# Storing one score row earlier, and separate engine orders for the last steps, in a graph attention and graph convolution kernel

### What does this kernel compute?

```python
# x: (8, 1024, 256), adj: (1024, 1024) of zeros and ones, W and weight: (256, 256)
# first layer (graph attention), with residual and layer norm
h = einsum('bnc,cf->bnf', x, W)
s1 = einsum('bnf,f->bn', h, a1)
s2 = einsum('bnf,f->bn', h, a2)
e = leaky_relu(s1[:, :, None] + s2[:, None, :], negative_slope=0.2) * adj
att = softmax(e, axis=2)
x = layernorm(x + elu(einsum('bij,bjf->bif', att, h) + beta * h))
# second layer (graph convolution), with residual and layer norm
deg = adj.sum(axis=1)
norm_adj = adj * deg_inv_sqrt[:, None] * deg_inv_sqrt[None, :]
support = einsum('bni,io->bno', x, weight)
x = layernorm(x + einsum('nm,bmo->bno', norm_adj, support) + bias)
```

### Which lines change?

The store of the s2 row becomes a function of its own. For batch 1 it is issued right behind the load of adjacency block 4 instead of behind that of block 7; for the later batches store and broadcast stay together. The steps from the last tile on (n = 63 to 71) run through a function `last_step` on GpSimd, ScalarE and VectorE, in which the operations stand in another order, and in which the low half of a scaled tile is made by one operation of VectorE instead of two of GpSimd. The last output pair of batch 6 moves by one step.

```diff
--- before.py
+++ after.py
@@ -187,11 +187,11 @@
         def batch_live(b):
             return 0 <= b < B
 
-        def steps(eng, step):
-
-
-
-            for g in range(-T // 2, (B + 1) * T):
+        def steps(eng, step, first=None, last=None):
+
+
+
+            for g in range(-T // 2 if first is None else first, (B + 1) * T if last is None else last):
                 step(g // T, g // T // 2, g // T % 2, g % T)
 
         def makes_h(b, t):
@@ -237,7 +237,7 @@
                 return b - 1, t - 4
             if b < B and t >= 5 and batch_live(b - 1):
                 return b - 1, t - 5
-            if t == 0 and batch_live(b - 2):
+            if t == (1 if b == B else 0) and batch_live(b - 2):
                 return b - 2, PAIRS - 1
             return None
 
@@ -277,11 +277,14 @@
                     sp.wait_ge(adjT_split[k - 4], 1)
                 sp.dma_start(adjT_raw(k), adjT[k]).then_inc(adjT_in[k], 16)
 
-            def broadcast_s2(b):
+            def store_s2(b):
 
                 sp.wait_ge(s_ready, (b + 1) * T)
                 sp.dma_start(s2_rows_d[b % 2].rearrange("m p -> p m"), s12[:, b % 2, :, 1],
                              allow_slow_non_contiguous=True).then_inc(s2_stored, 16)
+
+            def broadcast_s2(b):
+
                 sp.wait_ge(s2_stored, b * 16)
                 sp.wait_ge(z_ready, b * T)
                 sp.dma_start(s2b[:, :], s2_rows_d[b % 2:b % 2 + 1].rearrange("o m p -> o (m p)").to_broadcast([P, N])
@@ -310,6 +313,7 @@
                     if batch_live(b + 2):
                         load_xT(b + 2, q)
                 if batch_live(b + 1):
+                    store_s2(b + 1)
                     broadcast_s2(b + 1)
                 store_out(b - 1, 0)
                 store_out(b - 1, 1)
@@ -351,6 +355,7 @@
             load_adjT(3)
             load_adjT(6)
             load_adj(4)
+            store_s2(1)
             load_adjT(7)
             load_xT(2, 1)
             load_adj(5)
@@ -403,6 +408,41 @@
             rest_of_early_x(0, 1)
             rest_of_early_x(1, 3)
             rest_of_early_x(1, 1)
+
+            def last_step(b, half, u, t):
+
+                n = b * T + t
+                if out_pair(b, t):
+                    c, q = out_pair(b, t)
+                    m = c * PAIRS + q + 1
+                    two = slice(q % 2 * 2, q % 2 * 2 + 2)
+                    pool.wait_ge(result_ready, m)
+                    pool.wait_ge(ove_done, m)
+                    pool.tensor_tensor(o_rstd[:, two], o_var_eps[:, two], neg_half[:, 0:2],
+                                       ALU.pow).then_inc(orstd_done, 1)
+                    pool.wait_ge(orstd_done, m)
+                    pool.tensor_tensor(o_mean_rstd[:, two], o_mv[:, :, 0], o_rstd[:, two],
+                                       ALU.mult).then_inc(omean_rstd_done, 1)
+                    pool.wait_ge(omean_rstd_done, m + 1)
+                    pool.tensor_tensor(o_shift[:, two], o_mean_rstd[:, two], neg_one[:, :],
+                                       ALU.mult).then_inc(oshift_done, 1)
+                if live(b, t, -1):
+                    k = (n - 1) % SR
+                    one = slice(k, k + 1)
+                    pool.wait_ge(ve_done, n)
+                    pool.tensor_tensor(rstd[:, one], var_eps[:, one], neg_half[:, 0:1], ALU.pow).then_inc(rstd_done, 1)
+                    pool.wait_ge(rstd_done, n)
+                    pool.tensor_scalar(shift[:, one], mv[:, k, 0:1], rstd[:, one], -1.0, ALU.mult,
+                                       ALU.mult).then_inc(shift_done, 1)
+                if live(b, t, -2):
+                    s = slot(u, t, -2)
+                    pool.wait_ge(x1s_split, n - 1)
+                    pool.tensor_tensor(x1[:, s, :], x1[:, s, :], bias_bc[:, :], ALU.add).then_inc(x1b_done, 1)
+                if live(b, t):
+                    s = slot(u, t)
+                    pool.wait_ge(x_in[s // 2], (half + 1) * 16)
+                    pool.wait_ge(elu_done, n + 1)
+                    pool.tensor_tensor(x1[:, s, :], x1[:, s, :], elu[:, :], ALU.subtract).then_inc(r_done, 1)
 
             def step(b, half, u, t):
                 n = b * T + t
@@ -469,7 +509,8 @@
                     rest_of_adjT(2)
                     rest_of_adjT(3)
 
-            steps(pool, step)
+            steps(pool, step, last=NT - 1)
+            steps(pool, last_step, first=NT - 1)
 
 
         @block.scalar
@@ -588,6 +629,43 @@
                 wait(act, (att_half_done, att_done)[i], n + 1)
                 nc.scalar.activation(pt_hi[:, 4 * i:4 * i + 4, :], bank_pt[i][:, :].rearrange(
                     "p (k q) -> p k q", k=4), ACT.Copy).then_inc(pt_rounded, 1)
+
+            def last_step(b, half, u, t):
+
+                n = b * T + t
+                if live(b, t, 1):
+                    round_pt(n, 0)
+                if live(b, t, 3):
+                    make_z(n + 3)
+                if live(b, t, -2):
+                    k, s = (t - 2) % T, slot(u, t, -2)
+                    wait(act, x1s_used, n - 3)
+                    act.wait_ge(x1_ready, n - 1)
+                    nc.scalar.activation(x1s_hi[:, t % 2, :], x1[:, s, :], ACT.Copy,
+                                         scale=dis[:, k:k + 1]).then_inc(x1s_rounded, 1)
+                if live(b, t):
+                    act.wait_ge(att_done, n + 1)
+                    wait(act, r_done, n)
+                    act.wait_ge(x1s_split, n - 2)
+                    k = n % SR
+                    nc.scalar.activation(elu[:, :], bank_att[:, 0:D], ACT.Exp,
+                                         scale=inv_sum[:, k:k + 1]).then_inc(eu_done, 1)
+                    act.wait_ge(eu_done, n + 1)
+                    nc.scalar.activation(elu[:, :], elu[:, :], ACT.Relu, scale=-1.0,
+                                         bias=ones[:, :]).then_inc(em_done, 1)
+                if batch_live(b - 1) and t in (2, 3):
+                    round_gt(b - 1, t - 2)
+                if live(b, t, -1):
+                    k, s = (n - 1) % SR, slot(u, t, -1)
+                    act.wait_ge(shift_done, n)
+                    nc.scalar.activation(x1[:, s, :], x1[:, s, :], ACT.Identity, scale=rstd[:, k:k + 1],
+                                         bias=shift[:, k:k + 1]).then_inc(x1_ready, 1)
+                if live(b, t, 1):
+                    exp_of(n + 1)
+                if out_pair(b, t):
+                    normalize_out(*out_pair(b, t))
+                if live(b, t, 1):
+                    round_pt(n, 1)
 
             def step(b, half, u, t):
                 n = b * T + t
@@ -661,7 +739,8 @@
                 if n == 5:
                     check_adjT(7, 7)
 
-            steps(act, step)
+            steps(act, step, last=NT - 1)
+            steps(act, last_step, first=NT - 1)
 
 
         @block.vector
@@ -819,6 +898,66 @@
                 dve.wait_ge(em_done, n + 1)
                 dve.scalar_tensor_tensor(out=e, in0=bank_att[:, 0:D], scalar=neg_inv[:, k:k + 1],
                                          in1=e, op0=ALU.mult, op1=ALU.min).then_inc(elu_done, 1)
+
+            def last_step(b, half, u, t):
+
+                n = b * T + t
+                out = out_pair(b, t)
+                if live(b, t, -1):
+                    k = (n - 1) % SR
+                    dve.wait_ge(r_done, n)
+                    dve.bn_stats(stats[:, k, :], x1[:, slot(u, t, -1), :]).then_inc(stats_done, 1)
+                if out:
+                    c, q = out
+                    residual(c, q)
+                if batch_live(b - 1) and t in (2, 3):
+                    rest_of_gt(b - 1, t - 2)
+                if live(b, t, 2):
+                    leaky_of(n + 2)
+                if live(b, t, 2):
+                    mask_and_max(n + 2)
+                if live(b, t, -1):
+                    k = (n - 1) % SR
+                    dve.wait_ge(stats_done, n)
+                    dve.bn_aggr(mv[:, k, :], stats[:, k, :]).then_inc(mv_done, 1)
+                if out:
+                    for i in range(2):
+                        s = slot(c % 2, 2 * q + i)
+                        dve.wait_ge(r2_done, c * T + 2 * q + i + 1)
+                        dve.bn_stats(o_stats[:, i, :], x1[:, s, :]).then_inc(ostats_done, 1)
+                if out:
+                    p = c * PAIRS + q
+                    two = slice(q % 2 * 2, q % 2 * 2 + 2)
+                    dve.wait_ge(omean_rstd_done, p + 1)
+                    dve.wait_ge(ostats_done, 2 * p + 2)
+                    for i in range(2):
+                        dve.bn_aggr(o_mv[:, i, :], o_stats[:, i, :]).then_inc(omv_done, 1)
+                if live(b, t, 1):
+                    rest_of_pt(n, 0)
+                if out:
+                    dve.wait_ge(omv_done, 2 * p + 2)
+                    dve.tensor_scalar(o_var_eps[:, two], o_mv[:, :, 1], EPS, None, ALU.add).then_inc(ove_done, 1)
+                if live(b, t, 2):
+                    negate_max(n + 2)
```

(22 more changed lines are left out.)

### What did one profiled run look like?

How to read it: one execution, slowest core, us unless ns; L and a number is a source line. 1 busy time by engine, 2 the same in 40 slices (tenths; PEclk the granted TensorE clock), 3 DMA queues, 4 the chain that set the end, 5 groups by cost and what they waited for, 6 DMA issues and landing times.

```text
span 529.1 us, 10366 instructions
## 1 busy us (share of the span) xinstructions
PE 476.5 (90%) x3358; PEld 435.7 (82%) x3358; DVE 465.0 (88%) x1290; ACT 413.5 (78%) x771; POOL 387.8 (73%) x526
## 2 busy tenths in 40 slices
PE   5756897999899999999999998999999998999963
PEld 4755786999898998989898898979898898889943
DVE  5999976999898989999899998999899988999636
ACT  4868866898689868897789967888789967997642
POOL 4455763986599767996699766997699767877653
PEclk9969998999999999999999999999999999999988
DMA  8671212011132111311122111321232011300112
GB/s 282 273 280 50 81 42 79 21 42 21 61 99 82 42 34 68 109 53 22 61 100 81 41 46 57 99 61 22 61 100 81 2 28 73 101 2 1 40 41 80
DMA packets 25049, 38.61 MB, mean 73 GB/s; under 512 B 9377, under 2 KB 9505, under 8 KB 24994
## 3 DMA queue, kind: packets, MB, share of 16 engines
q1 hardware_dynamic: 24994, 37.92, 22.4%
HBM read 29.49 MB, written 8.42 MB: 72 GB/s over the span
## 4 chain that ended last, share of the span: by engine, by line
DVE 30%; PE 22%; DMA 18%; POOL 11%; ACT 9%; issue 8%; SPq 1%; POOLq 0%; ACTq 0%; DVEq 0%
PE bank_att L968 10%; DMA s_rows_d<-s 8%; DMA s2b<-s_rows_d 6%; PE bank_acc L1012 5%; DVE score L799 5%; DVE pt_lo L811 4%; DVE score L790 4%; PE bank_mix L968 3%; PE bank_pt L1005 3%; DMA xT_sb<-xT_d 3%; ACT score L575 3%; POOL elu L417 2%; POOL xs_lo L387 2%; DVE gt_lo L754 2%; POOL x1s_lo L421 2%
## 5 line engine op out<-in xcount | busy, mean ns | idle before, releaser
L968 PE MATMUL bank_att<-h_hi,pt_hi 128*128 128x256 f32 x512 | 147.0, 287 | 11.6 <-DVE pt_lo L811 8.5
L968 PE MATMUL bank_att<-h_lo,pt_hi 128*128 128x256 f32 x512 | 144.9, 283 | 0.0
L968 PE MATMUL bank_att<-h_hi,pt_lo 128*128 128x256 f32 x512 | 144.9, 283 | 0.0
L968 PEld LDWEIGHTS bank_att<-h_hi,pt_hi 128*128 128x128 f32 x512 | 97.2, 190 | 23.4 <-DVE elu L820 10.4
L968 PEld LDWEIGHTS bank_att<-h_lo,pt_hi 128*128 128x128 f32 x512 | 97.3, 190 | 1.5
L968 PEld LDWEIGHTS bank_att<-h_hi,pt_lo 128*128 128x128 f32 x512 | 97.3, 190 | 0.0
L790 DVE SCALAR_TENSOR_TENSOR score<-score 128x1024 f32<-128x1024 f32 x64 | 82.3, 1287 | 13.5 <-ACT score L575 13.3
L421 POOL TENSOR_TENSOR x1s_lo<-elu,x1s_hi 128x256 fp32r<-128x256 f32 x64 | 66.1, 1032 | 35.1 <-ACT x1s_hi L600 29.7
L1005 PE MATMUL bank_pt<-ident,score 128*128 128x128 f32 x512 | 68.9, 277 | 22.0 <-DVE score L777 20.9
L811 DVE TENSOR_TENSOR pt_lo<-bank_pt,pt_hi 128x512 fp32r<-128x512 f32 x128 | 82.1, 680 | 3.6 <-ACT pt_hi L589 2.0
L575 ACT ACTIVATE score<-s2b,s 128x1024 f32<-128x1024 f32 x64 | 73.6, 1149 | 12.0 <-DMA s2b<-s_rows_d 11.9
(11 more groups left out here) (156 smaller groups left out, 1115.9 us busy)
## 6 DMA issues: line engine op xcount, KB each, us to landing
x<-x_d SPq DMA_DIRECT2D x32, 256.0 KB, 2.8
out_d<-x SPq DMA_DIRECT2D x32, 256.0 KB, 2.0
xT_sb<-xT_d SPq DMA_DIRECT2D x26, 256.0 KB, 2.7
adj_sb<-adj_d SPq DMA_DIRECT2D x8, 512.0 KB, 4.8
adj_sb<-adjT_d SPq DMA_DIRECT2D x7, 512.0 KB, 5.3
s2b<-s_rows_d SPq DMA_DIRECT2D x7, 512.0 KB, 4.3
x<-xT_d SPq DMA_DIRECT2D x6, 256.0 KB, 4.0
x<-adjT_d SPq DMA_DIRECT2D x1, 512.0 KB, 11.0
```

The costliest lines, as they stand in the source:

```text
L968: mm = pe.matmul(bank, lhs[l](p), rhs[r](p), start=first and j == 0, stop=last and j == len(passes) - 1, skip_group_check=skip)
```

### What were the times without the change?

| | |
|---|---|
| median of 3 runs | 534.4 us (532.28 to 535.16) |
| profiled execution, its own time | 530.92 us |
| its span in the profile | 529.1 us |
| mean granted TensorE clock | 0.98 |
| TensorE matmuls busy | 476.5 us (90%) |
| VectorE busy | 465.0 us (88%) |
| ScalarE busy | 413.5 us (78%) |
| GpSimd busy | 387.8 us (73%) |

### What did the forecast say?

The prediction took ScalarE's wait at the border from batch 0 to batch 1 and the GpSimd path at the end as the limits: 3.8 + 2.7 = 6.5 us off 534.4 gives 527.9 us, range 525.0 to 531.5.

### What happened to the run time?

The kernel now needs 1.7% less time.

| | before | with the change |
|---|---|---|
| median | 532.3 us (530.76 to 535.16, 6 runs) | 523.62 us (521.9 to 525.06, 6 runs) |
| ratio | | 0.9826, 95% interval 0.9801 to 0.9851 |
| span of the profiled execution | 529.1 us | 522.0 us |
| mean granted TensorE clock in it | 0.98 | 0.982 |

The kernel became faster by 1.74%. With 532.3 us as the base this is 532.3 x (1 - 0.9826) = 9.3 us, and by the interval 7.9 to 10.6 us; the two medians differ by 8.7 us. The three runs of before that were added after the prediction lowered the base from 534.4 to 532.3 us.

What follows compares the result with a forecast made beforehand.

Steps and rivals of the forecast that it cites:

- both mechanisms: Border from batch 0 to 1: early store ends ScalarE's idling, 3.8 us; end: GpSimd steps leave the path, net 2.7 us.
- The wait of 3.78 us goes altogether: Border from batch 0 to 1: broadcast starts 4.7 us earlier, so all 3.78 us of ScalarE's idling should go.
- Later batches only shift: Batches behind the border keep their order and only move earlier; no further gain or loss was claimed.
- The path behind the last attention tile: Last attention tile to last accumulation, running through GpSimd: claimed to get about 2.7 us shorter, net.
- The operations that were to leave: End path: low half, power, two normalizations and scaling, 3.1 us, plus two GpSimd steps and second low half, some 1.8 us.
- what came to the front: End path: VectorE's last-tile statistics, the power and shift, and VectorE's low half, hidden before, add about 2.2 us.
- the sum of 3.8 + 2.7 = 6.5 us: Whole kernel: border gain plus net end gain, taken off 534.4 us to give 527.9 us.
- The way to the other side: Loads behind the early store queue for 10.85 us, VectorE's cast waits: loss of 4.4 us, 538.8 us; slower had chance 0.04.

### Why was the prediction wrong?

The forecast was 527.9 us with a range from 525.0 us; measured were 523.6 us. The direction and both mechanisms held, and the size was too small. The main cause of the gain is that a wait of ScalarE for a score row at the border from batch 0 to batch 1 went away, and with it TensorE's idle stretch of 3.52 us: from the score tile ahead of the border to the third behind it the kernel took 21.27 us instead of 26.55 us, 5.28 us less. The second cause is a path at the end that is 3.2 us shorter. With the early store alone the kernel took 0.9922 of the time of before (0.9897 to 0.9948), with the new last steps alone 0.9934 (0.9912 to 0.9956); the two gains, 0.78% and 0.66%, add up to 1.44% on one chip, against 1.74% (1.49 to 1.99) for the whole change where the forecast was tested; the wait was 3.78 us there in the kernel before, and 2.63 us on that chip with the store put back alone.

1. The wait of 3.78 us goes altogether: right. The store was issued at 33.38 us instead of 62.80 us, the broadcast started right behind the last score tile of batch 0, and the first tile of batch 1 no longer waited. A run with the wait made longer was 2.8 us slower (1.4 to 4.3 us), so such a wait is not taken up as a whole by what comes later.
2. Later batches only shift: right. The gain was 3.88 us at the third score tile of batch 1 and 3.95 us at the last tile of the kernel.
3. The path behind the last attention tile is 2.7 us shorter up to the last accumulations: right, 2.64 us, but in part by luck. The operations that were to leave last 4.86 us in the trace, as counted (4.9 us), but GpSimd's sum with the bias left the path too, 0.65 us (503.78 to 504.43 us) that were not counted; and what came to the front lasts 2.9 us and not 2.2 us, with ScalarE's high half of the last tile, 0.52 us, among it. The two misses cancel. With only the output pair moved the path was 1.3 us shorter and not the 2.35 us (505.91 to 508.26 us) that the pair takes on the path before, as other small GpSimd steps took its place. The other 1.3 us came with the rest of the new orders, the low half on VectorE among them; which of these brings how much was not measured.
4. The failed step is the sum of 3.8 + 2.7 = 6.5 us. It priced the waits and left TensorE's clock out. In the kernel before, the granted clock was 0.57 from 84 to 88 us, behind the idle stretch of 3.52 us, and 0.50 from 512 to 514 us, behind idle stretches of 1.60 and 2.33 us at the end. Transposes and accumulations at the border took 5.37 us instead of 3.77 us, and the last accumulations 2.25 us instead of 1.68 us. With these, 5.28 + 2.64 + 0.57 = 8.5 us, inside the measured 7.9 to 10.6 us. This is the price in one pair of executions and not a fixed one: with the old store and a wait of 2.63 us, TensorE was idle for 2.37 us at the border and the clock did not fall, and the 0.57 us at the end are not there in every execution with the old end (below). That the clock, and not the operands or the transfers of that stretch, made the work at the border long was shown, by one trace each, in a pair of kernels with a still longer wait: with TensorE idle for 4.16 us the granted clock fell to 0.50 and the same work took 5.39 us, and with 36 needless matmuls in the idle stretch the clock stayed at 1.00 and it took 3.83 us, at equal waits of 4.42 and 4.43 us. For the end of the kernel the same cause is only argued from the clock's rows. On the clock the Trainium skill, page "TensorE: Matmul & The Clock Gate", "Part 1: The HAM clock gate", says that the throttled state is the default and that activity releases it, with 1.2 and 2.4 GHz as the two levels; the 0.50 and 1.00 of this case's rows agree with that.
5. The rest of the miss is the base. The forecast started from 534.4 us, the median of three runs; with three more runs the kernel before had a median of 532.3 us, 2.1 us lower. A forecast in per cent would not have paid for this: the lower end of the range, 525.0 us, is 0.9824 of 534.4 us, and the measured ratio is 0.9826.
6. The way to the other side, that loads behind the early store queue up and hold VectorE's cast of adjacency-transpose block 7, did not happen. That load was issued at 36.51 us, and the cast started at 49.43 us straight behind the operation before it, with no idle time of VectorE, as in the kernel before (48.72 us).

The traces leave one thing open. Between the first and the eighth score tile the changed kernel lost 49.17 - 47.85 = 1.3 us against the kernel before. Its granted clock was 0.50 from 53 to 55 us, where the kernel before had 1.00, but the kernel with the last steps alone, without the early store, had 0.50 there too. With the early store this stretch took 49.17 and 50.55 us in two traces, and without it 47.85 to 49.33 us in six; whether the store itself costs something there is not settled. The last steps alone, with the old store, took 49.15 us there, as much as the changed kernel.

### What carries over to other kernels?

A wait that leaves TensorE idle should be priced with the clock behind it: read the granted clock in the stretch after the wait, and the length of the same matmuls elsewhere, before the sum is made. A small store whose data is ready early belongs early in the issue list, and what it is worth is the time until the next condition of its reader, not its own 10.85 us. The change does this for one of seven rows: at the other six borders, where store and broadcast stay together, ScalarE still waited 8.4 us in all in the trace of the kernel after. On a path of small dependent operations the length of what is removed can be more than what its removal brings (2.35 us and 1.3 us here), since others that ran beside it take its place.

### What did the runs show of the hardware?

An idle stretch did not always bring the clock down. Behind 3.52 and 4.16 us it fell, and behind 2.37 and 2.58 us at the same place (the last steps alone, and the pair alone) it did not. Ahead of another tile's transposes near 52 us, TensorE was idle for 2.32 to 2.36 us in six of the traces; the clock was down to 0.50 behind it in four of them and stayed at 1.00 in two, the kernel before among these. Four of these six kernels run the same instructions up to there; the clock fell in two of them and not in the other two. From these transposes to those of the next tile it was 7.2 us in three of the four traces with the fall, 6.7 us in the fourth, where it came later, and 6.5 us in the two without. At the end it is alike: with the old orders TensorE was idle for 2.32 or 2.33 us ahead of the last accumulations in five traces, and they took 2.25 and 2.43 us in two of them, with the clock down to 0.50, and 1.67 to 1.68 us in three, with the clock at 1.00.

The s2 row of 4 KB took 9.4 to 10.9 us to store in the traces where it was issued behind adjacency block 7, while output stores of 256 KB landed in 2.0 us (median). On transfers of this size the Trainium skill, page "DMA: Bandwidth & Descriptors", section "Bandwidth", says that those under 64 KB are dominated by their descriptors; the trace agrees in so far as the size of the row does not set its time.
